# Vision tower, one core: the feed-forward's first products ahead of the first attention's query/key turns, a PSUM copy from ScalarE to VectorE, and two calls moved

## What was changed

On TensorE, `hidden(q)` goes ahead of `turn_qk0(a + 2)`, and `rank(d)` goes from behind `turn_heads(1, b)` to ahead of `scores1(b + 2)`, except in the iterations without a first attention (i > 15), where it stays. The copy of the turned queries and keys out of PSUM goes from ScalarE (`qk_out0`, deleted) to VectorE (`queries_keys_out`, new), where it stands between `norm(0, a + 4)` and `shifted(b + 1)`. On VectorE, `stats(a)` goes behind `queries_out(b + 2)` and `keys(b + 2)`.

```diff
--- before.py
+++ after.py
@@ -972,10 +972,10 @@
                     values0(a + 2)
                 if has(a):
                     turn_heads(0, a)
+                if has(q):
+                    hidden(q)
                 if has(a + 2):
                     turn_qk0(a + 2)
-                if has(q):
-                    hidden(q)
                 if has(p):
                     project_hidden(p)
                 if has(a):
@@ -985,6 +985,8 @@
                 if has(b):
                     turn_probs(b, 0)
                     turn_probs(b, 1)
+                if has(d) and not (has(b) and not has(a)):
+                    rank(d)
                 if has(b + 2):
                     scores1(b + 2)
                 if has(b):
@@ -1004,9 +1006,9 @@
                     stay_busy(1 if has(b + 2) else 3)
                 if has(b):
                     turn_heads(1, b)
-                if has(d):
-                    rank(d)
                 if has(b) and not has(a):
+                    if has(d):
+                        rank(d)
                     stay_busy(3)
                 if has(b):
                     project1(b)
@@ -1199,10 +1201,6 @@
                                              scale=DH ** -0.5)
                 m.then_inc(S["px_ready"], 1)
 
-            def qk_out0(t):
-                after(act, "qT_tr0", t + 1)
-                copy(view(qT[0][t % 2][:], [[3 * TT, 2], [1, 3 * TT]]), view(bank[4], [[512, 2], [1, 3 * TT]])).then_inc(S["qT_evac0"], 1)
-
             def squares(t):
                 after(act, "qk_ready0", t + 1)
                 after(act, "qx_ready0", t - 1)
@@ -1269,8 +1267,6 @@
                     squares(a + 3)
                 if has(a):
                     heads_out(0, a)
-                if has(a + 2):
-                    qk_out0(a + 2)
                 if has(a + 2):
                     values_out(0, a + 2)
                 if has(q):
@@ -1598,6 +1594,11 @@
                 step(v.bn_stats(fstat[:], h[:, t, :]))
                 v.bn_aggr(fmv[:, t, :], fstat[:]).then_inc(S["f_stat"], 1)
 
+            def queries_keys_out(t):
+                after(dve, "qT_tr0", t + 1)
+                v.tensor_copy(view(qT[0][t % 2][:], [[3 * TT, 2], [1, 3 * TT]]),
+                              view(bank[4], [[512, 2], [1, 3 * TT]])).then_inc(S["qT_evac0"], 1)
+
             def queries_out(t):
                 after(dve, "qT_tr1", t + 1)
                 v.tensor_copy(view(qT[1][t % 2][:], [[3 * TT, 2], [1, 3 * TT]]),
@@ -1684,6 +1685,8 @@
                     divide(0, a)
                 if has(a + 4):
                     norm(0, a + 4)
+                if has(a + 2):
+                    queries_keys_out(a + 2)
                 if has(b + 1) and has(a):
                     shifted(b + 1)
                 if has(a + 3):
@@ -1694,10 +1697,11 @@
                     scale_out(p)
                 if has(a):
                     residual(0, a)
-                    stats(a)
                 if has(b + 2):
                     queries_out(b + 2)
                     keys(b + 2)
+                if has(a):
+                    stats(a)
                 if has(a + 3):
                     head_norm(a + 3)
                 if has(q):
```

## The program it belongs to

```python
def _L0_attn_ref(x, qkv_weight, proj_weight):
    qkv = (x @ qkv_weight.T).reshape(Bx, Nx, 3, H, D).transpose(2, 0, 3, 1, 4)
    q, k, v = (qkv[0], qkv[1], qkv[2])
    q = _layer_norm(q) * SCALE
    k = _layer_norm(k)
    attn = jax.nn.softmax(jnp.einsum('bhnd,bhmd->bhnm', q, k), axis=-1)
    out = jnp.einsum('bhnm,bhmd->bhnd', attn, v)
    return out.transpose(0, 2, 1, 3).reshape(Bx, Nx, Cx) @ proj_weight.T

def _L0_ffn_ref(x0, w1, b1, alpha_w1, alpha_a1, w2, b2, alpha_w2, alpha_a2):
    x1 = jnp.einsum('bsd,hd->bsh', _quant_act(x0, alpha_a1), _quant_w(w1, alpha_w1))
    x1 = jnp.clip(jax.nn.gelu(x1 * alpha_w1 * alpha_a1.mean() + b1, approximate=False), -10.0, 10.0)
    x2 = jnp.einsum('bsh,dh->bsd', _quant_act(x1, alpha_a2), _quant_w(w2, alpha_w2))
    return x2 * alpha_w2 * alpha_a2.mean() + b2

# in reference():
h = jnp.concatenate([cls_tok rows, _L0_tok_ref(x, ...)], axis=1)        # 64 images of 26 tokens, width 192
h = h + _L0_attn_ref(_layernorm(h), ...)                                 # "first attention"
h = h + _L0_ffn_ref(_layernorm(h), ...)                                  # "feed-forward"
h = h + _L1_attn_ref(_layernorm(h), ...)                                 # "second attention"
h = h + _L1_ffn_ref(_layernorm(h), ...)                                  # router, experts
```

## Baseline

| what | value |
|---|---|
| time, median of 3 runs | 910.79 us (908.71 to 916.63) |
| the profiled execution, its own time and its span | 919.24 us, 916.5 us |
| mean granted TensorE clock of that execution | 0.948 |
| busy over the span: PE, DVE, ACT, POOL | 89%, 69%, 55%, 29% |
| one full iteration, 595.0 to 614.6 us | 19.60 us |
| busy in it: PE, DVE, ACT, POOL | 18.78, 13.43, 14.11, 12.03 us |
| granted clock in it | 1.00 |
| `rank`'s two products in it, at 609.77 and 609.93 us | 0.31 and 0.33 us |
| VectorE's copy of the second attention's queries, same shape as the moved copy (L1603) | 0.78 us |

### Its profile

One profiled execution on the slowest core, in us unless ns is written; L12 is line 12 of the kernel. 1 busy time (PEld: TensorE's weight loads), 2 busy tenths in 40 slices (PEclk: granted clock), 3 DMA queues, 4 the chain that ended last, 5 costly groups with the idle time before them and its releaser, 6 DMA issues.

```text
span 916.5 us, 17216 instructions
## 1 busy us (share of the span) xinstructions
PE 817.5 (89%) x6086; PEld 616.7 (67%) x6087; DVE 635.7 (69%) x1582; ACT 501.8 (55%) x947; POOL 267.9 (29%) x297
## 2 busy tenths in 40 slices
PE   4589989999999999868889899999997898789997
PEld 3446646666666565546666688788886777579997
DVE  6799999999999999444554656676667534444543
ACT  2576656677767676203664767677766543212321
POOL 1232202221111112020664754656433221202121
PEclk9999999999999999995997999999998787889999
DMA  8021221111111100000102212121231121421110
GB/s 238 19 76 53 68 77 50 64 49 49 49 50 50 48 32 32 0 19 1 48 6 49 50 42 55 28 56 32 53 72 28 31 49 30 176 104 39 35 48 2
DMA packets 38554, 47.11 MB, mean 51 GB/s; under 512 B 27842, under 2 KB 31727, under 8 KB 38138
## 3 DMA queue, kind: packets, MB, share of 16 engines
q1 hardware_dynamic: 36461, 43.26, 17.0%
q0 software_dynamic: 1728, 2.59, 0.9%
q10 hardware_dynamic: 288, 0.25, 0.1%
HBM read 37.13 MB, written 19.96 MB: 62 GB/s over the span
## 4 chain that ended last, share of the span: by engine, by line
PE 68%; DVE 11%; ACT 7%; issue 4%; POOL 2%; DMA 1%; POOLq 0%; SPq 0%; DVEq 0%; ACTq 0%
PE psum L635 16%; PE psum L1037 6%; PE psum L646 6%; PE psum L892 5%; PE psum L1050 4%; PE psum L726 3%; PE psum L611 3%; PE psum L904 3%; PE psum L881 3%; PE psum L774 2%; PE psum L600 2%; ACT gel L1215 2%; DVE wmapT L1384 2%; PE psum L701 1%; PE psum L918 1%
## 5 line engine op out<-in xcount | busy, mean ns | idle before, releaser
L635 PE MATMUL psum<-wmapT,hpix 126*96 126x400 f32 x512 | 191.2, 514 | 1.3 <-DVE samp L1391 1.3
L1384 DVE TENSOR_TENSOR wmapT<-wmapT,tentx 126x800 f32<-126x800 f32 (+1 forms) x128 | 136.1, 1064 | 6.6
L1104 ACT ACTIVATE wmapT<-pall,pixneg 126x800 f32<-126x800 f32 (+1 forms) x128 | 119.1, 955 | 20.1 <-POOL pall L462 19.7
L635 PEld LDWEIGHTS psum<-wmapT,hpix 126*96 126x96 f32 x512 | 79.8, 165 | 72.6 <-issue 69.7
L462 POOL PARTITION_BROADCAST pall<-prowx x16 | 32.5, 2030 | 282.4 <-issue 245.5
L1375 DVE TENSOR_SCALAR wmapT<-wmapT 126x800 f32<-126x800 f32 (+1 forms) x128 | 82.9, 648 | 1.3 <-ACT wmapT L1104 0.6
L646 PE MATMUL psum<-wdcn,samp 128*104 128x192 f32 x384 | 67.6, 334 | 11.2 <-issue 10.8
L646 PEld LDWEIGHTS psum<-wdcn,samp 128*104 128x104 f32 x384 | 62.8, 174 | 15.1 <-issue 14.9
L1307 ACT ACTIVATE hT<-psum 128x768 f32<-128x768 f32 x20 | 16.2, 812 | 81.6 <-PE psum L1037 81.6
L1037 PE MATMUL psum<-xgT,w1s 96*128 96x128 f32 x480 | 58.6, 284 | 0.0
L1037 PEld LDWEIGHTS psum<-xgT,w1s 96*128 96x128 f32 x480 | 58.1, 200 | 0.2 <-DVE xgT L1764 0.2
(11 more groups left out here) (238 smaller groups left out, 1685.7 us busy)
## 6 DMA issues: line engine op xcount, KB each, us to landing
slots_in<-in_empty SPq DMA_DIRECT2D x15, 686.0 KB
w<-in_e_w SPq DMA_DIRECT2D x16, 576.0 KB, 7.6
xcol<-in_xcol SPq DMA_DIRECT2D x32, 189.0 KB, 3.4
rel_scratch<-se SPq DMA_DIRECT2D x16, 375.4 KB
rel<-rel_scratch SPq DMA_DIRECT2D x64, 31.7 KB
xg<-slots_in SPq DMA_DIRECT2D x20, 98.0 KB, 1.9
wdcn<-in_dcn_w SPq DMA_DIRECT2D x1, 1152.0 KB
raw<-in_f_w SPq DMA_DIRECT2D x2, 576.0 KB, 8.7
```

The lines of the kernel that those rows point to most:

```text
L635: m = mm(samp_ps[b % 2][:C1, 0:TAPS * POS], hpix[t % 3][:, b, k, :], wmapT[t % 2][:, k, b, :, :], start=(k == 0), stop=(k == NK - 1))
L1104: nc.scalar.activation(wmapT[t % 2][:n, k, b, :, :], pall[t % 2][:n, 0, b, :, :], ACT.Abs, bias=pixneg[:n, 1 + k:2 + k]).then_inc(absy_rea ...
L1384: v.tensor_tensor(w, w, tentx[:n, b, :, :], ALU.mult).then_inc(map_ready, 1)
```

## Forecast, written ahead of the run

TensorE was taken to set the beat, 19.6 us in a full iteration. Nine iterations at 1.65 us make 15 us, some of it perhaps given back: 911 + 14 = 925 us; forecast 924 us, range 911 to 934.

## Timing with the edit

Slower: a run takes 7.1% more time than it did.

The changed kernel takes 975.11 us (median; 974.45 to 975.75) against 913.71 us for the kernel before: ratio 1.0709, 95% interval 1.0667 to 1.0750. It is slower by 7%, 61 us by these medians, nearly five times the 13 us forecast. The ratio is of fast runs alone; one slow run of the kernel before (922.51 us) counts in the median and not in the ratio, by which the loss is some 65 us.

What follows compares the result with a forecast made beforehand.

Steps and rivals of the forecast that it cites:

- The stall: VectorE's `shifted` waits behind the copy, `scale_out` starts 2.5 us later; 1.65 us a beat, 15 us over i = 5 to 13.
- TensorE's work was priced at the full clock: TensorE in full beats: 19.6 us with 18.8 us busy, lengthened by 1.65 us; no loss of clock was counted.
- the filling stage was taken to cost nothing: VectorE in iterations before i = 5: it waits idle in the copy's place anyway, so no loss was counted.
- The rank: TensorE, ahead of the second attention's scores: `rank` adds 0.5 us a beat and gives nothing back where it left.
- the last two iterations with a first attention: Iterations i = 14 and 15: the later `stats` may give back about 0.5 us each.

## Review

### Why the prediction was right in its direction and wrong in its size

**The main cause.** VectorE works in order, and its new copy waits for TensorE's turned queries and keys ahead of work that was ready long before. What stands behind the copy is late; TensorE waits for it; and the idle time brings TensorE's clock from 2.4 to 1.2 GHz for a good part of each beat. With nothing changed but the place of the copy, three steps further down VectorE's stream, the kernel took 915.7 us in place of 975.1, against 910.2 before. So 59 of the 65 us hang on the place of the copy. With the copy alone moved to the early place, and none of the change's other lines, the kernel took 955.1 us in a single run, 45 us above the one before; the other lines cost the remaining 20 us only in company with the early copy, and which of them does it was not tried.

**The stall: right, in mechanism and size.** Forecast was that `shifted` would wait behind the copy, `scale_out` would come 2.5 us late, the turn of the second attention's keys would wait for it, and a beat would grow by 1.65 us. Counted from the start of the pair of `hidden` and the first attention's turns, `scale_out` starts after 4.20 us in the changed kernel (i = 8) and after 1.79 us before, so 2.4 us later. TensorE waited 2.05 to 2.21 us ahead of those key turns in six of the nine full beats and 1.59 to 1.76 us in the other three, and its idle time in a beat rose from 0.82 to 2.48 us, by 1.66. With that wait filled with dummy products and the clock at 1.00, a beat took 21.09 us, 1.49 more than before. The Trainium skill, in "PSUM — Partial Sum Buffer", section "Engine vs sequencer instructions", calls the queues of ScalarE and VectorE strict FIFO; the trace agrees: in the filling stage VectorE sat idle for 6.54 us ahead of the copy, with the reduction behind it, whose input was ready 3 us before the copy began.

**The step that failed: TensorE's work was priced at the full clock.** The sum took each product at its length in the trace of before, where the granted clock was 1.00, and took for granted that idle time costs only itself. In a full beat of the changed kernel TensorE waits 2.05 us; in the 12 us from the end of that wait on, the mean granted clock is 0.72 (0.57 in the next beat), so it runs at the 1.2 GHz level for more than half of them, and the scores' 24 products take 2.37 us in place of 1.33. A beat's busy time rises from 18.78 to 21.90 us, 3.12 us on top of the stall of 1.66. With the wait left as it was and dummy products run in it, the kernel took 949.1 us and its full beats 21.09 us at a clock of 1.00: 26 us less than with the wait left idle, and 21.8 of them gained by the last turns of the full beats. The Trainium skill, in "TensorE: Matmul & The Clock Gate", section "What's actually happening", says that a gate sets TensorE's clock by how busy it has recently been; by that rule filling the wait with useless products should pay, and it did.

**The second step that failed: the filling stage was taken to cost nothing.** The forecast was that in the early iterations VectorE "waits idle in that place anyway". It did wait there, but for ScalarE's squares, and those come before the turns: 3 us before, in one such iteration. Behind the copy, the reduction of the squares starts late, 3.7 us after its input was ready; behind it stand GpSimd's root of 4.18 us and then, in VectorE's order, the rest of the iteration. TensorE's wait for the quantised tokens grew from 0.86 to 3.81 us in such an iteration. With the copy ahead in the filling stage alone, the kernel took 931.2 us, against 915.7 with it behind everywhere: 15 us.

**The rank: mis-sized.** Its 0.5 us ahead of the scores was charged as a loss in each beat. In the kernel with the copy moved back, the rank stands in the same place and a beat takes 19.24 us, 0.36 less than before. In that kernel's trace, the rank and the turns run where TensorE used to wait for VectorE's copy (0.41 us) and for ScalarE's GELU (0.30 us). That the rank gives nothing back where it left was right: TensorE now waits 0.43 us there for ScalarE's copy of the heads. So a full beat of the change is about a third of a microsecond shorter once the copy stands well, and yet that kernel measured 0.6% above the one before (915.7 against 910.2 us). Where these 5.5 us lie is open: the two traces don't show them, as the profiled execution of the kernel before was a long one and has the longer span (916.5 against 912.1 us).

**The account.** From 910.2 us: 5.5 us for the change with a well-placed copy; 15.4 us for the copy ahead in the filling stage; 18.0 us from there to the kernel with the stall in the full beats and dummy products in it (931.2 to 949.1); 26.0 us when the dummy products go and the clock falls. These are differences of neighbouring runs, some of them single. The third part is the one that the forecast priced, at 15 us, but it is not the stall alone: by the traces, 8.5 us of it lie in the one early iteration (i = 5) that took 23.99 us at a clock of 0.73 with the dummy products, and 15.48 us at 1.00 without stall and dummies. That 18 is near 15 is thus partly luck; the stall in a full beat (1.85 us, 21.09 against 19.24) is the better measure. The forecast was also that the last two iterations with a first attention would give back 1 us. The lag of the changed kernel ahead of the second attention's key turns went from 57.4 us at i = 13 to 57.1 at i = 15, so 0.3 us at most.

### What to carry to other kernels

When a wait moves onto an engine that works in order, look at what stands behind it in that engine's stream and when each of those was ready before; an instruction that waits belongs behind everything that doesn't need it. And where TensorE sets the beat at the full clock, as here, price a new wait twice: its own length, and the work behind it at the low clock, for which a beat of the same kernel at the low clock gives the number. If the wait can't be avoided, dummy products in it can hold the clock: here the kernel with them took 26 us less, though VectorE was as late as before.

### What the runs showed of the hardware

The length of one wait doesn't tell whether the clock will fall. With the copy alone moved, a wait of 1.50 us was followed by a clock of 1.00 in its beat (20.98 us), and the next one, also of 1.50 us at the same place, by a beat at 0.86 (24.24 us). The same is seen for a longer wait ahead of the second attention's turns: 1.90 us in the run with the copy ahead only in the filling stage, and the beat kept its clock (21.33 us); 2.00 us in the run with the copy behind `router_norm`, and the clock fell (24.61 us).

```profile
597.59 0.73 PE L840 MATMUL psum<-ident,qx 104*128 104x104 f32 x6 [1.90 <-issue]
```

```profile
578.25 0.73 PE L840 MATMUL psum<-ident,qx 104*128 104x104 f32 x6 [2.00 <-issue]
```

The trace names no releaser for these two, but the kernel and VectorE's rows do. Before it turns the queries, `turn_qk1` waits for the moved copy (`qT_evac0`), and the copy was late:

```profile
572.37 1.32 POOL L548 DMA_INDIRECT slots_in<-mrow,slot  x1 [2.55 <-issue]
...
574.61 0.65 DVE L1509 TENSOR_SCALAR xn<-h,mv,rstd 104x192 f32<-104x192 f32 x1 [2.22 <-POOL rstd L487]
...
577.35 0.80 DVE L1599 COPY qT<-psum 128x624 f32<-128x624 f32 x1
```

In this one iteration (i = 9) GpSimd's scatter of the first routed tile (L548) starts late, its `rstd` stands behind the scatter, and VectorE waits for `rstd` at `norm`. The same happens once in each of the six traces, with VectorE waiting 2.1 to 2.4 us. In the kernel before, ScalarE had made the copy on time; TensorE waited 1.39 us for `scale_out`, and the clock stayed at 1.00. So even a well-placed copy on VectorE hangs on what stands before it in that engine's stream.

In the changed kernel, the eight waits from i = 5 to i = 12, of 1.76 to 2.21 us, were each followed by a fall of the clock, and the last one, of 1.59 us, was not. What tips it stays open.
